# Top-2 experts: shares spread from 40 rows by one float32r product, weighed two experts behind, last two experts centred apart from the sum

## What was changed

The shares get 40 columns per token, the eight shares at 0 to 7 and once more at 32 to 39. They are turned once, at the third expert, to 40 rows of 512 tokens; ScalarE copies them as float32r, and VectorE replaces rows 32 to 39 by the shares less their rounded value. A 0/1 matrix `select` adds the two, so that one float32r product spreads an expert's shares to all partitions, where there were four float32 products of 128 columns. An expert is weighed two experts behind its hidden product instead of three. The last expert's spread goes to a bank of its own, ahead of its down products; its output is weighed from PSUM with the bias added, without the copy by ScalarE. The last two experts are not added to the sum but centred by products of their own into the same bank, and the sum's centring stands ahead of the last low products. The twelve warming products are gone, and the table of logarithm and exponential is loaded ahead of the squares of the norm.

```diff
--- before.py
+++ after.py
@@ -1206,6 +1206,10 @@
             mm.then_inc(self.down_ready, 1)
 
     def down(self, pe, k):
+        self.down_high(pe, k)
+        self.down_low(pe, k)
+
+    def down_high(self, pe, k):
         self.loaded(pe, k, "down")
         self.wait(pe, self.y_ready, k - 1)
         out = self.y_ps[:, k % 2]
@@ -1213,6 +1217,9 @@
             pe.wait_ge(self.high_ready, 2 * k + m + 1)
             for part, weight in enumerate(self.weights.part("down", self.order[k], m)):
                 pe.matmul(out, weight, self.h_high[:, k % 2, m], start=(m == 0 and part == 0), stop=False)
+
+    def down_low(self, pe, k):
+        out = self.y_ps[:, k % 2]
         for m in range(2):
             pe.wait_ge(self.low_ready, 2 * k + m + 1)
             mm = pe.matmul(out, self.weights.part("down", self.order[k], m)[1], self.h_low[:, k % 2, m], start=False, stop=(m == 1))
@@ -1626,6 +1633,8 @@
     NR, NS = 8, 2
     NE = NR + NS
     TT = W // P
+    LOW_ROW = 32
+    ROWS = LOW_ROW + NR
     with ExitStack() as ctx:
         def sb(name, shape, dt=F32):
             return ctx.enter_context(nc.sbuf_tensor(tag + name, shape, dt))
@@ -1649,18 +1658,26 @@
         higher = sb("higher", [P, TT, NR, NR])
         ties = sb("ties", [P, TT, NR, NR])[:]
         rank = sb("rank", [P, TT, NR])
-        share = sb("share", [P, TT, NR])
+        share = sb("share", [P, TT, ROWS])
+        share_rows = sb("share_rows", [ROWS, W], F32R)
+        select = sb("select", [ROWS, NR], F32R)
         total = sb("total", [P, W])
 
         logits_ready, logits_copied, logits_turned = sem("logits_ready"), sem("logits_copied"), sem("logits_turned")
         v_step = sem("v_step")
         shifted, exp_ready = sem("shifted"), sem("exp_ready")
+        zeroed, selected, rows_turned, rows_high, rows_split, share_copied = (
+            sem("zeroed"), sem("selected"), sem("rows_turned"), sem("rows_high"), sem("rows_split"), sem("share_copied"))
         token_share_ready, share_ready, weighed, summed = sem("token_share_ready"), sem("share_ready"), sem("weighed"), sem("summed")
         stored = g["stored"]
         centred_sum = sem("centred_sum")
         HW = W // 2
         y_halves = (ex.gate_ps[:, 0, 0:HW], ex.gate_ps[:, 1, 0:HW])
         norm = Norm(nc, sb, sem, g, centred_sum, y_halves, (ex.up_ps[:, 0, 0:HW], ex.up_ps[:, 1, 0:HW]))
+
+        def share_bank(k):
+            return ex.up_ps[:, 0] if k == NE - 1 else shares_ps[:, k % 2]
+
         block = ctx.enter_context(nc.Block())
 
         @block.sync
@@ -1673,21 +1690,41 @@
         @block.gpsimd
         def _(pool):
             ex.split_x_low(pool)
+            pool.memset(share[:], 0.0).then_inc(zeroed, 1)
             for k in range(NE):
                 ex.low(pool, k)
 
         @block.tensor
         def _(pe):
+            def turn_shares():
+
+                pe.wait_ge(token_share_ready, 1)
+                for t in range(TT):
+                    mm = pe.transpose(shares_ps[0:ROWS, 0, t * P:(t + 1) * P], share[:, t], ident[:])
+                mm.then_inc(rows_turned, 1)
+
             def spread_share(k):
 
-                if k >= NS:
-                    if k >= NS + 2:
-                        pe.wait_ge(weighed, k - NS - 1)
-                    pe.wait_ge(token_share_ready, 1)
-                    for t in range(TT):
-                        mm = pe.matmul(shares_ps[:, k % 2, t * P:(t + 1) * P], share[:, t, order[k]:order[k] + 1].to_broadcast([P, P]), ident[:],
-                                       start=True, stop=True)
-                    mm.then_inc(share_ready, 1)
+                if k < NS:
+                    return
+                if k == NS:
+                    pe.wait_ge(selected, 1)
+                    pe.wait_ge(rows_split, 1)
+                if k == NE - 1:
+                    pe.wait_ge(ex.h_ready, 2 * NE)
+                elif k >= NS + 2:
+                    pe.wait_ge(weighed, k - NS - 1)
+                pe.matmul(share_bank(k), select[:, order[k]:order[k] + 1].to_broadcast([ROWS, P]), share_rows[:],
+                          start=True, stop=True).then_inc(share_ready, 1)
+
+            def centre_part(value, start=False, stop=False):
+
+                for half, out in enumerate(y_halves):
+                    if stop:
+                        pe.wait_ge(weighed, NR + half)
+                    mm = pe.matmul(out, g["centre"][:], value[:, half * HW:(half + 1) * HW], start=start, stop=stop)
+                    if stop:
+                        mm.then_inc(centred_sum, 1)
 
             inputs.wait(pe)
             keep_warm(pe, g, shares_ps[:, 1], 4)
@@ -1700,22 +1737,23 @@
                     for t in range(TT):
                         mm = pe.transpose(shares_ps[:, 1, t * NR:(t + 1) * NR], logits[:, t * P:(t + 1) * P], ident[0:NR, 0:NR])
                     mm.then_inc(logits_turned, 1)
+                if k == 3:
+                    turn_shares()
                 if k >= 2:
                     ex.down(pe, k - 2)
                     spread_share(k - 2)
                 ex.up(pe, k)
-            for k in (NE - 2, NE - 1):
-                ex.down(pe, k)
-                spread_share(k)
-
+            ex.down(pe, NE - 2)
+            spread_share(NE - 2)
+            spread_share(NE - 1)
+            ex.down_high(pe, NE - 1)
             pe.wait_ge(ex.silu_ready, 2 * NE)
-            keep_warm(pe, g, ex.gate_ps[:, 0, HW:], 12)
-            pe.wait_ge(summed, NE - 2)
-            for half, out in enumerate(y_halves):
-                pe.matmul(out, g["centre"][:], total[:, half * HW:(half + 1) * HW], start=True, stop=False)
-            for half, out in enumerate(y_halves):
-                pe.wait_ge(weighed, NR + half)
-                pe.matmul(out, g["centre"][:], ex.y[:, NE - 1, half * HW:(half + 1) * HW], start=False, stop=True).then_inc(centred_sum, 1)
+            pe.wait_ge(summed, NE - 3)
+            centre_part(total[:], start=True)
+            ex.down_low(pe, NE - 1)
+            pe.wait_ge(weighed, NR - 1)
+            centre_part(ex.y[:, NE - 2])
+            centre_part(ex.y[:, NE - 1], stop=True)
             norm.last_tensor(pe, 0)
 
         @block.scalar
@@ -1732,10 +1770,15 @@
                     ex.high(act, k - 1)
                 if k >= 2:
                     ex.copy_y(act, k - 2)
+                if k == 3:
+                    act.wait_ge(rows_turned, 1)
+                    act.copy(share_rows[:], shares_ps[0:ROWS, 0]).then_inc(rows_high, 1)
             ex.high(act, NE - 1)
             ex.copy_y(act, NE - 2)
-            ex.copy_y(act, NE - 1)
-            norm.last_scalar(act, 0)
+            act.wait_ge(share_ready, NR)
+            act.copy(ex.u[:, 0], share_bank(NE - 1)).then_inc(share_copied, 1)
+            load_ln_exp(nc, act)
+            norm.last_scalar(act, 0, load=False)
 
         @block.vector
         def _(dve):
@@ -1747,6 +1790,7 @@
                 dve.wait_ge(v_step, done[0])
 
             four = [P, TT, NR, NR]
+            dve.tensor_tensor(select[:], ident[0:ROWS, 0:NR], ident[0:ROWS, LOW_ROW:ROWS], ALU.add).then_inc(selected, 1)
             inputs.wait(dve)
             dve.wait_ge(logits_turned, 1)
             step(dve.tensor_copy(gates[:], shares_ps[:, 1, 0:TT * NR].rearrange("p (t e) -> p t e", e=NR)))
@@ -1765,10 +1809,19 @@
             step(dve.tensor_reduce(sums[:], exps[:], AX_X, ALU.add))
             step(dve.reciprocal(inv[:], sums[:]))
             step(dve.tensor_tensor(exps[:], exps[:], inv[:, :, None].to_broadcast([P, TT, NR]), ALU.mult))
-            dve.scalar_tensor_tensor(share[:], rank[:], 1.5, exps[:], ALU.is_lt, ALU.mult).then_inc(token_share_ready, 1)
+            dve.wait_ge(zeroed, 1)
+            step(dve.scalar_tensor_tensor(share[:, :, 0:NR], rank[:], 1.5, exps[:], ALU.is_lt, ALU.mult))
+            dve.tensor_copy(share[:, :, LOW_ROW:ROWS], share[:, :, 0:NR]).then_inc(token_share_ready, 1)
 
             def weigh(k):
 
+                if k == NE - 1:
+                    dve.wait_ge(ex.down_ready, NE)
+                    dve.wait_ge(share_copied, 1)
+                    for _, columns in norm.halves():
+                        dve.scalar_tensor_tensor(ex.y[:, k, columns], ex.y_ps[:, k % 2, columns], ex.b_down[:, order[k]:order[k] + 1],
+                                                 ex.u[:, 0, columns], ALU.add, ALU.mult).then_inc(weighed, 1)
+                    return
                 dve.wait_ge(ex.y_ready, k + 1)
                 if k == 0:
                     step(dve.tensor_scalar(total[:], ex.y[:, k], 1.0 / NS, None, ALU.mult))
@@ -1777,20 +1830,21 @@
                     dve.scalar_tensor_tensor(total[:], ex.y[:, k], 1.0 / NS, total[:], ALU.mult, ALU.add).then_inc(summed, 1)
                     return
                 dve.wait_ge(share_ready, k - NS + 1)
-                if k == NE - 1:
-                    for _, columns in norm.halves():
```

(21 more changed lines are left out.)

## What the kernel has to compute

```python
def _swiglu_stacked(x, w1, b1, w2, b2, w3, b3):
    p1 = jnp.einsum('btd,ndh->nbth', x, w1) + b1[:, None, None, :]
    p2 = jnp.einsum('btd,ndh->nbth', x, w2) + b2[:, None, None, :]
    glu = jax.nn.silu(p1) * p2
    return jnp.einsum('nbth,nhd->nbtd', glu, w3) + b3[:, None, None, :]
scores = jax.nn.softmax(x @ gate_w + gate_b, axis=-1)          # 8 routed experts
weights, indices = jax.lax.top_k(scores, K)                    # K = 2
routed_all = _swiglu_stacked(x, rw1, rb1, rw2, rb2, rw3, rb3)
out_bted = jnp.transpose(routed_all, (1, 2, 0, 3))
gathered = jnp.take_along_axis(out_bted, indices[..., None], axis=2)
routed = jnp.sum(weights[..., None] * gathered, axis=2)
shared = _swiglu_stacked(x, sw1, sb1, sw2, sb2, sw3, sb3).mean(axis=0)
return shared + routed
...
x = _layernorm(x + _L1_ffn_ref(x, ...), axis=-1)
```

## Baseline

| | |
|---|---|
| time, median of 3 (lowest, highest) | 663.78 us (659.65, 670.86) |
| the profiled execution: its time, its span | 659.22 us, 657.4 us |
| spans of the eight cores | 652.7 to 657.4 us |
| mean granted TensorE clock by core | 0.944 to 0.959 |
| busy in the span: PE, DVE, ACT, POOL | 88%, 61%, 51%, 30% |
| first work of the chain in the last stage | 592.26 us |
| weighing of the last expert, both halves (VectorE) | 0.74 us |
| stretch from the last low part (POOL) to the end of the span | 646.49 to 657.4 us |

### One profiled run, no edit

The page is one execution under the profiler, slowest core; times in us unless marked ns, Lnnn a source line. Parts: engine busy times, 40 slices in busy tenths (PEclk is TensorE's granted clock), DMA queues, the critical chain, the costliest instruction groups (busy, mean ns, idle before and its releaser), DMA issues. The chain is left out here.

```text
span 657.4 us, 11089 instructions; the slowest of 8 cores (652.7 to 657.4 us)
## 1 busy us (share of the span) xinstructions
PE 581.5 (88%) x4459; PEld 416.8 (63%) x4459; DVE 402.4 (61%) x706; ACT 333.0 (51%) x563; POOL 197.1 (30%) x164
## 2 busy tenths in 40 slices
PE   6899999848999999998999897798699895988996
PEld 4677777636677666776666573365477682555884
DVE  2655555578677677774278745799869622423455
ACT  3376777735667766665355428000034503555663
POOL 1436776660001000000035324122444002443552
PEclk9799999968999999998999899799989958899999
DMA  8900000002211221110000005000000000200000
GB/s 233 305 0 2 0 1 0 1 14 45 33 35 38 44 49 27 37 20 1 1 1 0 1 0 193 1 1 0 1 2 3 2 2 5 81 1 1 0 1 16
DMA packets 23090, 19.72 MB, mean 30 GB/s; under 512 B 18368, under 2 KB 20160, under 8 KB 22144
## 3 DMA queue, kind: packets, MB, share of 16 engines
q1 hardware_dynamic: 23040, 19.03, 11.2%
HBM read 15.09 MB, written 0.26 MB: 23 GB/s over the span
## 5 line engine op out<-in xcount | busy, mean ns | idle before, releaser
L835 PE MATMUL s_s_ps<-s_Kbd,s_Qbd 128*128 128x512 f32 x216 | 65.0, 440 | 18.7 <-DVE s_E L1035 9.4
L966 ACT ACTIVATE s_E<-s_E 128x1024 f32<-128x1024 f32 x36 | 38.1, 1059 | 73.5 <-DVE s_E L1035 73.5
L1033 DVE TENSOR_REDUCE s_top<-s_s_ps 128x16 f32<-128x1024 f32 x36 | 44.1, 1224 | 39.0 <-PE s_s_ps L835 25.4
L1268 POOL TENSOR_TENSOR s_h<-s_u,s_a 128x512 f32<-128x512 f32 x16 | 20.2, 1283 | 143.5 <-ACT s_u L1237 143.5
L835 PEld LDWEIGHTS s_s_ps<-s_Kbd,s_Qbd 128*128 128x128 f32 x216 | 41.4, 206 | 31.3 <-issue 19.6
L862 PEld LDWEIGHTS s_o_ps<-s_Vbd,s_PT 128*64 128x64 f32 x1152 | 36.5, 138 | 18.1 <-ACT s_PT L996 12.5
L1035 DVE TENSOR_TENSOR s_E<-s_s_ps,s_top 128x1024 f32<-128x1024 f32 x36 | 44.1, 1224 | 1.2
L862 PE MATMUL s_o_ps<-s_Vbd,s_PT 128*64 128x18 f32 x1152 | 40.1, 213 | 3.8 <-ACT s_PT L996 3.8
L2251 ACT ACTIVATE s_share<-s_E 128x128 f32<-128x128 f32 (+7 forms) x8 | 5.5, 686 | 74.5 <-DVE s_E L2379 74.5
L996 ACT COPY s_PT<-s_t_ps 128x512 f32<-128x512 f32 x72 | 38.3, 583 | 8.7 <-PE s_t_ps L849 8.4
L849 PE MATMUL s_t_ps<-ident,s_E 128*128 128x128 f32 x288 | 39.9, 283 | 0.0
(11 more groups left out here) (470 smaller groups left out, 1493.5 us busy)
## 6 DMA issues: line engine op xcount, KB each, us to landing
s_Kbd<-s_K SPq DMA_DIRECT2D x112, 32.0 KB
s_C<-in_ctxT SPq DMA_DIRECT2D x9, 256.0 KB, 2.9
others<-in_xT SPq DMA_DIRECT2D x1, 1792.0 KB, 12.1
s_raw_experts<-in_s_gate SPq DMA_DIRECT2D x1, 1280.0 KB, 8.0
s_raw_experts<-in_s_up SPq DMA_DIRECT2D x1, 1280.0 KB, 10.6
s_raw_experts<-in_s_down SPq DMA_DIRECT2D x1, 1280.0 KB, 6.6
s_w_down<-in_s_down SPq DMA_DIRECT2D x1, 1024.0 KB, 8.9
s_raw_experts<-in_s_gate SPq DMA_DIRECT2D x1, 1024.0 KB, 11.3
```

Of the source, the lines that this page charges most:

```text
L835: mm = pe.matmul(s_ps[:, b], Qbd[u][:, q, at], Kbd[:, u, k, at], start=(q == 0), stop=(q == k == 1 and not masked))
L966: act.activation(E[:, pr % 2], E[:, pr % 2], ACT.Exp, scale=DH ** -0.5).then_inc(exp_ready, 1)
L1033: dve.tensor_reduce(top[:, e], s, AX_X, ALU.max).then_inc(top_ready, 1)
```

## Measured

Change in run time: -0.54%.

The kernel takes 659.22 us in the median of 22 runs, where the kernel before takes 663.90 us. The ratio is 0.9946 with a 95% interval of 0.9926 to 0.9966: 0.5% faster, about 3.6 us (2.3 to 4.9 us by the interval). It is nearer to 1 than the quotient of the two medians because it leaves out the slow runs, in which the cores of a die showed a lower granted clock. The profiled execution took 658.83 us, with a span of 657.0 us. Spans say little here: in the profiled executions the cores began the last stage's router product anywhere from 588.4 to 593.3 us before and from 587.7 to 597.1 us after, by work that the change doesn't touch. The last stage itself repeats to a tenth of a microsecond on all eight cores, and the granted clock in its loop is 1.00 before and after, so it is read by itself.

The account below looks back on a forecast made before the run. The prediction took TensorE to bound the last stage nearly throughout. Its terms, 4.0 - 0.35 + 2.2 + 1.2 = 7.0 us less, gave 656.7 us from the median; it said 655.5 us, range 651 to 661.

Parts of the forecast that it names:

- the six spreads in the loop: Last stage's expert loop, on TensorE: each new spread takes 0.23 us instead of 0.89, saving 0.66 us, 4.0 us in all.
- the table load: Norm at the end: the 1.28 us load moves ahead of the squares into ScalarE's wait, about 1.2 us less.
- The order at the end: Last expert: spread and sum's centring come ahead of GpSimd's last low products, warming products go; net 2.2 us less.
- The turning of the shares: Last stage, new work: charged like the four transpositions of the logits, 0.35 us more.
- The copy and the subtraction of the rows: Last stage: fall into idle time of ScalarE and VectorE and should land before the first spread asks for them.
- The way named for a slower kernel: Loop: each spread waits for VectorE's weighing and summing, 1.5 us per period, 9 us in six; about 666 us.
- The point forecast: Whole kernel: 655.5 us, below the sum's 656.7 us because the lowest run before was 659.65 us.

## Review

### Why the prediction was right in its direction and wrong in its size

The forecast was 655.5 us, a sum of 7.0 us and a little more off the time before; the kernel measures 659.22 us, 0.5% less than before (ratio 0.9946, 0.9926 to 0.9966). In the trace the last stage and its norm lose 4.14 us. Of the missing 2.9 us, 2.4 lie in one term, the six spreads in the loop, and 0.3 in the table load.

**The main cause: the price of passing between 128 and 40 rows.** A spread, the product that brings one expert's shares to all partitions, was taken at 0.23 us, like every other float32r product of 512 columns in this kernel, so that each should save 0.66 us of its 0.89. But it takes 0.43 us, and the up product behind it 0.43 instead of 0.23. A spread costs 0.63 us and saves 0.26; six in the loop save 1.56 us and not 4.0. With the shares padded to 128 rows of which 112 hold no share, and nothing else changed, spread and follower take 0.23 us each, and the stretch from the router product to the first residual falls from 53.98 to 51.52 us; the kernel then runs at 0.9867 (0.9836 to 0.9898) of the time before. With 72 rows it is 51.71 us. With 40 rows and the weights written out in full, instead of one column repeated, it stays at 53.99 us. So the number of rows is the cause, not how the columns are read, and not the semaphore waits, which all these kernels share. At both passages the weight loads don't run under the product ahead: they sit idle for 0.36 and 0.24 us until that product is all but over, while with 72 and with 128 rows no load around a spread of the loop sits idle.

The Trainium skill's page "TensorEngine Tiling (Array Packing)", section "Tiling Modes", under "Key Properties", says that changing the tiling mode drains the TensorE, and its list of modes has 64-row tiles beside the full 128 rows. The trace agrees with it in the idle times of the loads, with 40 rows and with 72, which is more than a 64-row tile holds; that a product over 40 rows is run in another mode is an inference that no run shows directly. The page "TensorE: Matmul & The Clock Gate" of the Trainium skill, in the table of its section "Why this matters for your kernels", counts a single product over 32 rows as long as one over 128. Between products over 128 rows that isn't so for the 40 rows here, 0.63 us in all against 0.23; behind another product over 40 rows it is, 0.23 us.

The price of 0.23 us was read from two products over 128 rows behind others over 128 rows, where there is no passage. The trace of the kernel before did show one: the four transpositions of the router's logits are products over 8 rows, and their first weight load sat idle for 0.36 us behind the gate products, although the logits had been ready since 595.06 us.

```profile
597.43 0.32 PEld L1701 LDWEIGHTS s_shares_ps<-ident,s_logits 8*128 8x128 f32 x4 [0.36 <-issue]
```

**The order at the end: right in size, by a narrow margin and in part by luck.** It was forecast that the last spread and the centring of the sum would hide behind GpSimd's last low parts and the warming products go, for 2.2 us. Measured: 12.98 us from the last expert's first gate product to the first residual before, 10.58 after; less the 0.26 us of the spread in it, 2.14 us. But the chain there now runs along TensorE and not GpSimd; the two are nearly level, as GpSimd's last low parts run from 646.09 us for 2.98 us and TensorE's product of them starts in the chain at 649.24. The two spreads at the end cost 0.4 us more than forecast (0.43 and 0.23 us, and 0.22 us in the down products behind them), and it wasn't foreseen that this would fit beside GpSimd's work: with the shares padded to 128 rows the 0.4 us are gone, yet the stretch from the router product to the first residual gains only 2.46 us, of which 2.4 are the loop's. With the four float32 products a spread put back and the new order kept, that stretch takes 56.03 us, only 1.2 less than before the change; so 0.9 of the 2.14 us come off only because the spreads there are shorter too. That kernel took 0.9974 of the time before (0.9945 to 1.0003).

```profile
646.09 2.98 POOL L1267 TENSOR_TENSOR s_h_low<-s_h,s_h_high 128x512 fp32r<-128x512 f32 x2 [0.41 <-ACT s_h_high L1250]
```

**The table load: right in kind, too large.** Of its 1.28 us, 1.2 should have come off; 0.88 did. The forecast left 0.08 us for the logarithm's wait for its variance. The load had stood ahead of the logarithm, but the product that makes the variance ran under it, and that takes 0.71 us until the logarithm can start (651.96 to 652.67 us after); ScalarE now sits idle for 0.36 us ahead of the logarithm. Before, that product began at 651.50 us and the load ended at 653.18, so only 0.97 us were to be had; the two logarithms then took 0.91 us instead of 0.84.

**The turning of the shares: nearly right.** The four transpositions that make rows of the shares were charged at 0.35 us and take 0.44. The copy and the subtraction of the rows did fall into idle time: the first spread follows the down products in the chain with nothing between, at 619.39 us.

**The way named for a slower kernel**, each spread waiting for VectorE's weighing and summing, didn't come: no spread in the chain waits for VectorE.

**The point forecast went beyond the sum.** It took off 1.2 us more, because the lowest run before lay under the median; no step of the kernel stood behind that. With 0.26 us for a spread the same sum gives 1.56 - 0.35 + 2.2 + 1.2 = 4.6 us against 4.14 measured.

### What to carry to other kernels

Before a product over few rows is put among products over all 128, price the passage in and the passage out: here, over 40 rows, 0.20 us each, nearly as much as a product of 512 columns (0.23 us), while padding with rows of zeros cost TensorE nothing. If products over few rows must be, put them behind one another: the second of two took 0.23 us. When a price is taken from a profile, see whether the neighbours were of the same kind, and look for idle time ahead of weight loads wherever the number of rows changes; the product behind a new one can pay as much as the new one itself. And an order of work that hides a piece behind another engine holds only as long as the piece is short enough: with the old spreads the end here gained 1.2 us and not 2.1.

### What the runs showed of the hardware that was not expected

- At a granted clock of 1.00, a float32r product over 40 rows between products over 128 rows took 0.43 us and lengthened the next by 0.20; over 72 rows it took 0.24 us and over 128 rows 0.23, and neither lengthened the next.
- At that passage the weight load loses its place ahead: 0.36 us idle before the load for 40 rows and 0.24 us before the next for 128, against none with 72 or 128 rows. Loads for 64 rows (bf16) and for 8 rows (transpositions) behind products over 128 rows waited 0.36 us too.
